# Moving a kernel's side work behind every second attention head

## The chip, the cores and the metric

One core of one Trainium2 chip. The metric is the device time of one execution in microseconds (us), lower is better. TensorE is written PE, its weight loads PEld, VectorE DVE, ScalarE ACT, GpSimd POOL and SyncE SP.

## The reference

A pre-layernorm block in fp32 over 8 batches of 256 tokens with 128 features: attention with 16 heads of width 8 and rotary embedding, then a mixture of 8 experts of hidden width 512, two per token, each with room for 384 token slots.

```python
x = x + attn(layernorm(x))        # q, k, v = h @ W.T + b; rope(q), rope(k)
                                  # softmax(q k^T / sqrt(8)) v @ Wo.T + bo
x = x + moe(layernorm(x))
# moe: probs = softmax(h @ w_router); gate, eidx = top_k(probs, 2); gate /= sum(gate)
# pos = cumsum(one_hot(eidx)) - 1; a (token, choice) whose pos >= 384 is dropped
# expert_in[e, pos] = h[token]; out = relu(expert_in @ w1 + b1) @ w2 + b2
# y[token] = sum of gate * out over the token's two slots
```

## The kernel before

The attention runs as a software pipeline over steps s = -1 to 9, one batch a step, and each engine's program is written out by hand as a loop over steps and, in it, over the 16 heads h. Order between engines is kept by semaphores alone; each engine takes its instructions strictly in the order written.

`attend(s, h)` on TensorE issues four matmuls of 64 or 62 rows by 256 columns: two score products of batch s (L438), whose result ScalarE exponentiates (`probs`, L734, two PSUM banks in turn), and two of batch s+1 (L443), which VectorE reduces to row maxima (`reduce`, L950, three banks in turn). Batch s sits on one half of the partitions and batch s+1 on the other. The score product of head h waits for `probs` of head h-2, the maximum product for `reduce` of head h-3.

Between heads the other work of four batches is placed:

- for batch s+3: `project_qk` (L401 to 403), `rotate_qk` on VectorE (L933)
- for batch s+2: `project_swapped` (L401 to 403), which waits for `rotate_qk`; `rotate_swapped` on VectorE (L933); then `split_rope` on GpSimd (L265, L270, L272) and `move`, six transfers on SP (L314)
- for batch s+1: `project_v` (L421), `max_transpose` (L432) with `split_max` on GpSimd (L1251, L1252) before it, `copy_max` on ScalarE (L739) and `move_max` on SP (L322) behind it. The moved maxima are needed by heads 0 (first half) and 8 (second half) of the batch's scores
- for batches s and s-1: `values` (L475, 16 matmuls of 32 columns, four calls a batch), `copy_o`, `o_transpose` (L489), `normalise` (L964, L966), `on_transpose` (L496), `copy_on`, `project_out` (L506), `norm2_stats` (L974 to 982), `deviation2` on GpSimd (L1203, L1204), `shift_norm2` (L957)
- for batch s-2: `norm2` on ScalarE (L768), `xn2_transpose` (L525), `copy_xn2`, `router` (L531), `choose` on VectorE (L988 to 994, with the differences L992 and the one-hot rows L994), `positions` (L541 to 545), `place` (L1005 to 1021), and `dispatch` on GpSimd, four indirect transfers (L1242) to `rows`.

GpSimd takes in each step: `split_max` of the first half (after head 7's maximum), `dispatch(s-2)`, `deviation2(s-1)`, the residual sum, `split_max` of the second half, `split_x`, `split_rope`. The last attention step, s = 7, has places of its own (`at(s, head, last)` gives `last` there).

SP also loads the expert weights (steps 1 to 4, two experts a step) and fills `pairs` with zeros in four transfers of 512 KB, L349. Behind the steps, batch 7 is normalised, routed and placed alone, with `spin` (L385, matmuls on zeros whose result nobody reads) in TensorE's gaps. Then the 8 experts follow (L684 to 688 first product, L702 second). `gather(e)` (L673) transposes the rows of expert e, which SP loads when all dispatches have landed.

## Time and profile before

| | |
|---|---|
| median of 3 runs | 236.28 us (235.9 to 236.37) |
| the profiled execution | 236.45 us, span 234.6 us |
| busy in the span | PE 211.3 (90%), DVE 173.4 (74%), POOL 130.1 (55%), ACT 128.2 (55%) |
| chain that ended last | PE 64%, DVE 11%, DMA 7%, issue 6%, ACT 5%, POOL 4% |

The table's shares are of the whole span: the attention steps end near 158 us, batch 7 is routed until about 172 us, the experts' products end near 217 us, and the last sums take the rest. An engine's busy time counts the modelled length of each instruction; of instructions that follow each other, one starts before the modelled end of the other, so the distance between starts is what a piece of work takes from its engine.

### The profile page before, as it was taken

What the parts mean: (1) busy time and instruction counts of PE and PEld (TensorE: products, weight loads), DVE (VectorE), ACT (ScalarE), POOL (GpSimd) and SP (SyncE); (2) the same over time, 40 slices, a digit from 0 to 9 for tenths busy, and PEclk for the clock granted to TensorE, in tenths of its full rate; (3) what the DMA queues carried; (4) which work ended last, traced back from release to release, by engine and by line L of the source; (5) the groups of instructions that cost most, each with busy time, mean ns of one, the idle gap of its engine ahead of it and who ended that gap; (6) DMA issues with size and microseconds to landing.
All of it is one profiled execution on the core that took longest, in us unless ns stands there. A gap on an engine that the chain in (4) does not pass through costs nothing.

```text
span 234.6 us, 5269 instructions
## 1 busy us (share of the span) xinstructions
PE 211.3 (90%) x1800; PEld 146.7 (63%) x1806; DVE 173.4 (74%) x502; ACT 128.2 (55%) x272; POOL 130.1 (55%) x212
## 2 busy tenths in 40 slices
PE   7899988999999999998998989999897999999134
PEld 2455664666656757665655656555366999999022
DVE  5888897889999999998997992465542577775043
ACT  7343677677677776965777778672231244431001
POOL 5768677450837847847546073543562665675400
PEclk9999999999999999999999999999998899999857
DMA  6424173606427228249252041210007210111196
GB/s 219 109 76 145 54 274 102 165 9 187 126 72 228 71 72 225 74 118 276 77 178 87 6 135 42 75 38 23 4 0 205 81 57 34 36 59 47 36 333 201
DMA packets 28603, 25.58 MB, mean 109 GB/s; under 512 B 3443, under 2 KB 23945, under 8 KB 28576
## 3 DMA queue, kind: packets, MB, share of 16 engines
q1 hardware_dynamic: 24384, 18.27, 27.0%
q0 software_dynamic: 2240, 4.97, 6.1%
q10 hardware_dynamic: 1952, 1.99, 2.6%
q8 instruction: 15, 0.25, 0.4%
q14 instruction: 12, 0.10, 0.1%
HBM read 10.56 MB, written 8.64 MB: 82 GB/s over the span
## 4 chain that ended last, share of the span: by engine, by line
PE 64%; DVE 11%; DMA 7%; issue 6%; ACT 5%; POOL 4%; SPq 2%; POOLq 0%; DVEq 0%; ACTq 0%
PE bank L438 12%; PE bank L475 8%; PE bank L702 8%; PE bank L385 7%; DVE negmax L950 6%; PE bank L443 3%; PE bank L688 2%; PE bank L684 2%; POOL rows L1242 2%; PE bank L685 2%; PE bank L399 2%; DMA QK<-mT 2%; DMA P<-pairs 2%; PE bank L401 2%; ACT P L734 2%
## 5 line engine op out<-in xcount | busy, mean ns | idle before, releaser
L734 ACT ACTIVATE P<-bank 128x512 f32<-128x512 f32 x128 | 71.8, 593 | 29.1 <-PE bank L438 27.6
L950 DVE TENSOR_REDUCE negmax<-bank 128x2 f32<-128x512 f32 x128 | 82.3, 683 | 6.8 <-PE bank L443 6.3
L438 PE MATMUL bank<-QK 64*128 64x256 f32 x256 | 53.3, 314 | 3.4 <-ACT P L734 1.3
L443 PE MATMUL bank<-QK 62*128 62x256 f32 x256 | 53.0, 315 | 0.1
L438 PEld LDWEIGHTS bank<-QK 64*128 64x128 f32 x256 | 35.6, 185 | 22.3 <-issue 10.9
L1242 POOL DMA_INDIRECT rows<-pay,dest x32 | 32.1, 1003 | 21.7 <-issue 10.5
L443 PEld LDWEIGHTS bank<-QK 62*128 62x128 f32 x256 | 35.3, 185 | 3.5 <-issue 1.8
L475 PE MATMUL bank<-P,VA 128*32 128x256 f32 x512 | 34.3, 385 | 0.5 <-ACT P L734 0.4
L1352 POOL DMA_INDIRECT pairs<-P,token x24 | 23.5, 978 | 11.8 <-issue 4.9
L385 PE MATMUL bank<-idle 128*128 128x512 bf16 x76 | 23.4, 420 | 1.5 <-DVE one L1024 1.2
L702 PE MATMUL bank<-w2s,P 128*128 128x128 f32 x192 | 23.3, 276 | 0.1
L702 PEld LDWEIGHTS bank<-w2s,P 128*128 128x128 f32 x192 | 22.3, 192 | 0.5 <-DVE P L1146 0.5
L882 ACT ACTIVATE P<-bank,b1s 128x384 f32<-128x384 f32 x16 | 9.3, 582 | 22.6 <-PE bank L688 22.6
L475 PEld LDWEIGHTS bank<-P,VA 128*32 128x32 f32 x512 | 13.5, 109 | 9.8 <-ACT P L734 1.7
L1251 POOL TENSOR_SCALAR mparts<-negmax 128x16 fp32r<-128x16 f32 x16 | 3.3, 204 | 28.1 <-DVE negmax L950 28.1
L933 DVE SCALAR_TENSOR_TENSOR rot<-bank,W,C 128x256 f32<-128x256 f32 x32 | 13.9, 477 | 2.3 <-PE bank L399 1.1
L385 PEld LDWEIGHTS bank<-idle 128*128 128x128 bf16 x82 | 8.3, 105 | 10.9 <-issue 3.8
L1146 DVE TENSOR_SCALAR P<-bank,b1s 128x384 f32<-128x384 f32 x16 | 9.7, 615 | 6.7 <-PE bank L688 6.7
L684 PE MATMUL bank<-QK 128*128 128x384 f32 x32 | 12.0, 376 | 0.7 <-ACT QK L876 0.6
L688 PE MATMUL bank<-QK 128*128 128x384 f32 x32 | 11.7, 367 | 0.0
L759 ACT ACTIVATE P<-xin,shift,rstd 128x128 f32<-128x128 f32 x16 | 6.7, 482 | 9.2 <-DVE shift L925 9.2
L265 POOL TENSOR_TENSOR rope<-rot 128x512 f32<-128x512 f32 x7 | 8.9, 1273 | 4.5 <-DVE rot L933 4.5
(155 smaller groups left out, 362.8 us busy)
## 6 DMA issues: line engine op xcount, KB each, us to landing
QK<-parts SPq DMA_DIRECT2D x48, 128.0 KB
w1s<-w SPq DMA_DIRECT2D x8, 256.0 KB, 4.7
w2s<-w SPq DMA_DIRECT2D x8, 256.0 KB, 5.1
pairs<-blank SPq DMA_DIRECT2D x4, 512.0 KB
QK<-rows SPq DMA_DIRECT2D x9, 195.0 KB, 3.9
rows<-blank POOLq DMA_DIRECT2D x2, 780.0 KB, 4.6
xin<-x SPq DMA_DIRECT2D x8, 128.0 KB, 3.8
P<-pairs SPq DMA_DIRECT2D x4, 256.0 KB, 5.1
```

The lines of the kernel that those rows point to most:

```text
L385: mm(ps[:, 0:cols], idle[:, 0:128], idle[:, 0:cols], start=True, stop=True)
L438: return mm(score_ps[h % 2][:, T * t:T * t + T], q[head_rows(b), h, 1, 128 * t:128 * t + 128], q[head_rows(b), h, 0, :], start=True, stop= ...
L443: return mm(max_bank(b * HEADS + h)[:, T * t:T * t + T], q[used, h, 0, 128 * t:128 * t + 128], q[used, h, 1, :], start=True, stop=True)
L475: i = mm(pv_ps[32 * j:32 * j + 32, T * grp:T * grp + T], VA[:, b % 2, c + 32 * j:c + 32 * j + 32], P[:, (4 * n + j) % 8, T * t:T * t + T], ...
L684: mm(h, w1p[:, j, 0, cols], xeT[:, j, 0], start=True, stop=False)
L688: mm(h, w1p[:, j, 0, cols], xeT[:, j, 1], start=False, stop=True).then_inc(h_ps, 1)
L702: last = mm(ye[:, 128 * t:128 * t + 128], hT[:, c, 128 * t:128 * t + 128], w2s[:, e, c], start=(c == 0), stop=(c == CHUNKS - 1))
L734: fn(P[:, h % 8], score_ps[h % 2][:], ACT.Exp, scale=float(HD) ** -0.5).then_inc(prob_ok, 1)
L933: i = V.scalar_tensor_tensor(out=into[:, n], in0=ps[:, T * n:T * n + T], scalar=W[:, W_BIAS + first + n:W_BIAS + first + n + 1], in1=C[:, ...
L950: V.tensor_reduce(negmax[:, h // HALF, :, h % HALF], max_bank(g)[:].rearrange("p (t k) -> p t k", t=TILES), axis=AX.X, op=ALU.max, negate= ...
L1242: G.indirect_dma_start(out=rows, out_offset=bass.IndirectOffsetOnAxis(ap=dest[:, p, t, c:c + 1], axis=0), in_=pay[:, p, c, t], in_offset=N ...
L1352: G.indirect_dma_start(out=pairs, out_offset=bass.IndirectOffsetOnAxis(ap=token[:, e, t:t + 1], axis=0), in_=yg[:, e % 2, t], in_offset=No ...
```

## The change

In steps up to s = 6 TensorE does its other work only behind odd heads. ScalarE's and VectorE's programs move with it. `values(s-1, 3)` goes from head 1 to 3, `router` from 3 to 5, `project_v` from 4 to 5, `values(s, 0)` from 6 to 7 and ahead of `positions`, `o_transpose` from 8 to 9, `values(s, 1)` from 8 to 11, `on_transpose` from 10 to 11, `project_out` from 12 to 13, `project_qk` from 14 to 13. On VectorE `rotate_swapped` goes behind head 1's maximum, `choose` from 3 to 5, `place` from 5 to 7, `normalise` from 7 to 9, `norm2_stats` from 12 to 13. The zeros of `pairs` are written in steps 5 to 8. For batch 7 `place` computes the gates ahead of its wait for the positions and leaves out two updates that nobody reads. Three `spin` matmuls stand ahead of `gather(1)`.

```diff
-                if 4 <= s <= 7:
+                if 5 <= s <= 8:
...
-                    if h == 1 and live(s - 1):
+                    if h == at(s, 3, 1) and live(s - 1):
                         values(s - 1, 3)
...
-                    if h == 3 and live(s - 2):
+                    if h == at(s, 5, 3) and live(s - 2):
                         router(s - 2)
...
-                    if h == 4 and live(s + 1):
+                    if h == 5 and live(s + 1):
                         project_v(s + 1)
-                    if h == at(s, 6, 5) and live(s - 2):
+                    if h == 5 and s == BATCHES - 1:
                         positions(s - 2)
-                    if h == at(s, 6, 5) and live(s):
+                    if h == at(s, 7, 5) and live(s):
                         values(s, 0)
-                    if h == 8 and live(s - 1) and s < BATCHES - 1:
-                        o_transpose(s - 1)
-                    if h == at(s, 8, 10) and live(s):
-                        values(s, 1)
-                    if h == at(s, 10, 5) and live(s - 1):
-                        on_transpose(s - 1)
+                    if h == 7 and live(s - 2) and s < BATCHES - 1:
+                        positions(s - 2)
                     if h == 9 and live(s + 1):
                         max_transpose(0, s + 1)
-                    if h == at(s, 12, 7) and live(s - 1):
+                    if h == 9 and live(s - 1) and s < BATCHES - 1:
+                        o_transpose(s - 1)
+                    if h == at(s, 11, 10) and live(s):
+                        values(s, 1)
+                    if h == at(s, 11, 5) and live(s - 1):
+                        on_transpose(s - 1)
+                    if h == at(s, 13, 7) and live(s - 1):
                         project_out(s - 1)
...
-                    if h == 14 and live(s + 3):
+                    if h == 13 and live(s + 3):
...
+                    spin(bank[0], 3)
...
             def place(b):
...
-                dve.wait_ge(pos_ok, b + 1)
                 dve.wait_ge(e2_ok, b + 1)
                 dve.wait_ge(pay_ok, b + 1)
+                if b == BATCHES - 1:
+                    link(V.tensor_scalar(den[:], e2[:], 1.0, None, ALU.add))
+                    link(V.reciprocal(pay[:, p, 0, :, D:D + 1], den[:].unsqueeze(2)))
+                    V.tensor_tensor(pay[:, p, 1, :, D], pay[:, p, 0, :, D], e2[:], ALU.mult)
+                dve.wait_ge(pos_ok, b + 1)
...
+                if b == BATCHES - 1:
+                    link(V.tensor_reduce(slot[:], hit[:], axis=AX.X, op=ALU.add))
+                    V.tensor_scalar(over[:], slot[:], float(CAPACITY), float(NOWHERE), ALU.is_ge, ALU.mult)
+                    link(V.scalar_tensor_tensor(out=base[:], in0=besti[:, :, 0:TOPK], scalar=float(CAPACITY), in1=slot[:],
+                                                op0=ALU.mult, op1=ALU.add))
+                    V.tensor_tensor(dest[:, p], base[:], over[:], ALU.add).then_inc(slot_ok, 1)
+                    return
...
-                    if h == 0 and s >= 0 and live(s + 2):
+                    if h == 1 and s >= 0 and live(s + 2):
                         rotate_swapped(s + 2, psB)
-                    if h == 3 and live(s - 2):
+                    if h == at(s, 5, 3) and live(s - 2):
                         choose(s - 2)
...
-                    if h == 5 and live(s - 2):
+                    if h == at(s, 7, 5) and live(s - 2):
                         place(s - 2)
...
-                    if h == 7 and live(s - 1) and s < BATCHES - 1:
+                    if h == 9 and live(s - 1) and s < BATCHES - 1:
                         normalise(s - 1)
-                    if h == at(s, 12, 9) and live(s - 1):
+                    if h == at(s, 13, 9) and live(s - 1):
                         norm2_stats(s - 1)
```

ScalarE's copies move to the heads that fit: `copy_max` of the second half to 3, `copy_v` to 5, `exp_gap` to 6, `second_rows` to 7, `copy_on` to 11.

## Rows read from the trace of the kernel before

**Rows 1.** Busy time by window, step 3: length, PE, PEld, DVE, ACT, POOL, PEclk, DMA share, GB/s.

```profile
78.98:94.93 15.95, 15.70 (x173) 10.51 (x174) 15.40 (x48) 12.03 (x26) 11.28 (x20) 1.00 0.46 130
```

**Rows 2.** Timeline of TensorE, steps 1 and 2: start, length (us), engine, line, operation, tiles.

```profile
45.70 0.38 PE L401 MATMUL bank<-xparts,wparts 128*128 128x256 f32 x1
...
60.69 0.39 PE L401 MATMUL bank<-xparts,wparts 128*128 128x256 f32 x1
...
66.49 0.18 PE L541 MATMUL bank<-seen,every 128*128 128x8 bf16 x1 [0.38 <-DVE onehot L994]
...
71.06 0.38 PE L438 MATMUL bank<-QK 64*128 64x256 f32 x1
...
71.49 0.44 PE L496 MATMUL bank<-C,On 128*128 128x128 f32 x2
...
76.34 0.38 PE L438 MATMUL bank<-QK 64*128 64x256 f32 x1
...
77.01 0.38 PE L401 MATMUL bank<-xparts,wparts 128*128 128x256 f32 x1
...
77.91 1.07 PE L475 MATMUL bank<-P,VA 128*32 128x256 f32 x16
```

**Rows 3.** Timeline of VectorE, the closing L957 of steps 1 to 6, and step 3.

```profile
60.92 0.15 DVE L957 SCALAR_TENSOR_TENSOR shift<-mv,rstd 128x2 f32<-128x2 f32 x1
...
77.42 0.16 DVE L957 SCALAR_TENSOR_TENSOR shift<-mv,rstd 128x2 f32<-128x2 f32 x1
...
79.85 1.29 DVE L950 TENSOR_REDUCE negmax<-bank 128x2 f32<-128x512 f32 x2 [0.28 <-PE bank L443]
...
81.80 0.60 DVE L994 TENSOR_TENSOR onehot<-besti,C 128x32 bf16<-128x32 uint32 x1
...
93.37 0.15 DVE L957 SCALAR_TENSOR_TENSOR shift<-mv,rstd 128x2 f32<-128x2 f32 x1
...
126.25 0.16 DVE L957 SCALAR_TENSOR_TENSOR shift<-mv,rstd 128x2 f32<-128x2 f32 x1 [0.47 <-POOL rstd L1204]
...
141.22 0.16 DVE L957 SCALAR_TENSOR_TENSOR shift<-mv,rstd 128x2 f32<-128x2 f32 x1 [0.49 <-POOL rstd L1204]
```

**Rows 4.** Groups of instructions by line, VectorE: tiles, count, busy us, mean ns of one.

```profile
L992 DVE TENSOR_TENSOR gap<-best 128x2 f32<-128x2 f32 x8 | 3.2, 400 | 0.0
...
L994 DVE TENSOR_TENSOR onehot<-besti,C 128x32 bf16<-128x32 uint32 x8 | 1.9, 243 | 0.3
```

**Rows 5.** Timeline of GpSimd, step 3 and start of step 4.

```profile
81.73 0.63 POOL L270 TENSOR_SCALAR parts<-rope 128x512 fp32r<-128x512 f32 x1 [0.19 <-POOL rope L265]
...
87.15 1.07 POOL L1242 DMA_INDIRECT rows<-pay,dest  x1 [0.49 <-issue]
...
98.18 1.29 POOL L272 TENSOR_TENSOR parts<-rope,parts 128x512 fp32r<-128x512 f32 x1
```

**Rows 6.** Timeline of TensorE and VectorE, start of step 6.

```profile
127.38 0.44 PE L525 MATMUL bank<-C,pay 128*128 128x128 f32 x2 [0.55 <-ACT pay L768]
...
128.32 1.29 DVE L950 TENSOR_REDUCE negmax<-bank 128x2 f32<-128x512 f32 x2 [0.70 <-PE bank L443]
```

**Rows 7.** Timeline of SyncE's queue and TensorE, step 4 to 5.

```profile
104.05 0.68 SPq L322 DMA_DIRECT2D QK<-mT  x1
...
109.10 0.38 PE L438 MATMUL bank<-QK 64*128 64x256 f32 x1 [0.80 <-DMA QK<-mT]
```

**Rows 8.** Timeline of VectorE and GpSimd, placing of batch 7.

```profile
167.63 0.25 DVE L1005 TENSOR_TENSOR hit<-onehot,bank 128x16 f32<-128x16 bf16 x2 [0.45 <-PE bank L545]
...
169.00 0.15 DVE L1021 TENSOR_TENSOR pay<-pay,e 128x2 f32<-128x2 f32 x1
...
169.94 1.11 POOL L1242 DMA_INDIRECT rows<-pay,dest  x1 [1.47 <-DVE pay L1021]
```

**Rows 9.** Busy time by window around expert 1's start; columns as in the first group.

```profile
177.60:178.69 1.09, 0.14 (x3) 0.01 (x1) 0.56 (x1) 0.00 (x0) 0.00 (x0) 1.00 1.08 292
...
180.50:183.70 3.20, 3.20 (x10) 3.12 (x11) 0.93 (x2) 1.28 (x3) 1.24 (x8) 0.50 0.88 247
```

More of the change, by code:

```diff
@@ L349, in _ @@
                     sp.dma_start(
-                        pairs[0:PAIRS, :].rearrange("(p r) d -> p r d", r=PER_PART)[:, n * (s - 4):n * (s - 4) + n],
+                        pairs[0:PAIRS, :].rearrange("(p r) d -> p r d", r=PER_PART)[:, n * (s - 5):n * (s - 5) + n],
                         blank[:, 0:1, 0:D].to_broadcast([128, n, D])).then_inc(pairs_set, 16)
@@ L832, in _ @@
                         copy_xn2(s - 2)
-                    if h == 2 and live(s):
+                    if h == at(s, 3, 2) and live(s):
                         copy_max(1, s)
@@ L836, in _ @@
                         copy_o(s - 1)
-                    if h == 4 and live(s + 1):
+                    if h == 5 and live(s + 1):
                         copy_v(s + 1)
-                    if h == at(s, 4, 3) and live(s - 2):
+                    if h == at(s, 6, 3) and live(s - 2):
                         exp_gap(s - 2)
@@ L843, in _ @@
                         norm1(7)
-                    if h == at(s, 6, 4) and live(s - 2):
+                    if h == at(s, 7, 4) and live(s - 2):
                         second_rows(s - 2)
-                    if h == 10 and live(s - 1) and s < BATCHES - 1:
+                    if h == 11 and live(s - 1) and s < BATCHES - 1:
                         copy_on(s - 1)
```

## The prediction

> **What bounds the kernel now.** I read the page's busy shares first, then the busy time by window for each attention step, then the timelines of TensorE, VectorE and GpSimd side by side, and last the waits. The reader should see in [rows 1] that in a middle step of 15.95 us TensorE counts 15.70 us busy and VectorE 15.40. Both are nearly full, so relief of TensorE alone is worth only what VectorE can follow. The page cannot say more, since it averages steps with different limits.
>
> TensorE, step 1 to 2: from one project_swapped to the next the distance is 14.99 us in step 1 and 16.32 in step 2 [rows 2]. One head's four products alone, between two other pieces, take 71.06 to 71.49, 0.43 us; two heads together take 76.34 to 77.01, 0.67 us [rows 2]. The second head of a pair costs 0.24 instead of 0.43: a saving of 0.19 for every lone head that gets a partner. A step has ten groups of heads now (pairs 0/1, 2/3, 5/6, 7/8, 11/12, 13/14 and lone 4, 9, 10, 15), eight afterwards. One real wait stands in it, 0.38 us before positions for the one-hot rows [rows 2].
>
> VectorE: I measure a step from one closing L957 to the next, since it is the last thing VectorE does for it. Step 3 takes 93.37 - 77.42 = 15.95, and 0.28 of that is waiting for TensorE at head 2's maximum. L994 takes 0.60; the eight of them take 1.93 together, 0.19 for each of the others, so 0.41 is too much [rows 3, 4]. What is left, 15.95 - 0.28 - 0.41 = 15.26, is VectorE's own work: the **floor** of a full step. Two maxima in a row take 1.29 with their tail, some 0.6 each from start to start [rows 3].
>
> **The change, part by part.**
>
> *Fewer groups on TensorE.* Four lone heads become two pairs: 2 x 0.19 = 0.4. Pieces that now stand next to each other (project_swapped with xn2_transpose, router with project_v, max_transpose with o_transpose, project_out with project_qk) save about 0.1 each at the joint, less one joint lost (max_transpose with router): 0.3. Sum 0.7 a step. Of step 2's 16.3 some 0.9 is waiting (0.38 is shown, the rest is smaller), so TensorE's work falls from 15.4 to 14.7, below VectorE's floor of 15.26. From here VectorE is the bound in steps 2 to 6, and what counts is where it starves.
>
> The Trainium skill, TensorEngine Tiling (Key Properties), says that a change of tiling mode drains TensorE. Counting by that alone, values' 32-column products are a mode too, and the changes fall from 24 to 19 a step; at the 0.1 that a joint costs here this would be 0.5, against the 0.7 from the rows. Neither alters who is the bound.
>
> *Step 0, about -0.5.* TensorE is already light here. VectorE now reduces head 1 before rotate_swapped, and the chain from head 7's maximum through GpSimd's split of the weights to project_qk(3) starts some 0.5 earlier. Bounds 0 and 1.2.
>
> *Step 1, about -1.05.* No choose, place or dispatch yet, so VectorE's floor is near 13.1 (15.26 less these two pieces, about 0.9 and 1.3) and TensorE bounds. It needs 14.99 - 0.6 of small waits - 0.7 = 13.7, plus about 0.2 of a wait behind head 9 for the maxima's split: 13.9. Bounds -0.5 (only half the joints) and -1.9 (VectorE's floor).
>
> *Steps 2 to 6, about -1.15.* Three effects.
>
> (a) xn2_transpose now stands directly behind project_swapped, without values(s-1, 3) in between, which covered it with 1.0 us (L475 lasts 1.07 [rows 2]). In step 6, which has no project_swapped, the row shows what comes: after L957 at 126.25 the transposition starts at 127.38, 1.13 later, TensorE waits 0.55 and VectorE starves 0.70 at head 2 [rows 3, 6]. Queued behind it are heads 2 and 3 and all that follows, and ScalarE's copy_xn2, which stands ahead of its exponential of head 2. In steps 2 to 5 VectorE has heads 0, 1 and the rotation (0.6 + 0.6 + 0.8 = 2.0) to do meanwhile, and head 2's maximum is ready at 1.13 + 0.37 + 0.57 = 2.07: it starves 0.1 only. In step 6 it has 1.2 and starves 0.85.
>
> (b) Behind heads 2 and 3 now stand values (1.0) and max_transpose (0.32). Pair to pair TensorE takes 0.67 + 1.32 = 1.99 and VectorE 1.2, and no backlog is left from (a): it starves 0.78 at head 4 in each step. From there choose (0.9) and place (1.3) give TensorE room, and it stays ahead to the end of the step; positions now finds the one-hot rows ready.
>
> (c) L994's 0.60 us end with GpSimd's L270, which runs 81.73 to 82.36 [rows 3, 5]; in steps 2, 4 and 5 the difference L992 is lengthened likewise: the eight of it take 3.2 us [rows 4] where 0.14 each would be 1.1, and 1.9 of the excess falls in these three steps. choose now comes some 5.3 us after L957, its two operations at 5.9. GpSimd's three rope instructions follow its dispatch at a fixed distance (87.15 to 98.18 + 1.29, 12.3 us [rows 5]), dispatch follows place by about 0.8, and place now ends 7.5 us before L957: the last of them ends about 5.6 after L957. choose just misses them.
>
> The Trainium skill, SBUF — State Buffer (Who interferes with whom), says that a VectorE instruction with two SBUF inputs is blocked by a GpSimd instruction that reads SBUF, for its whole length. The rows agree: the end times coincide. By that rule a miss by 0.3 us is luck, and a hit costs up to the 1.28 us of L272.
>
> So a full step takes 15.2 + 0.1 + 0.78 = 16.1. Steps 2 to 4: 48.3. Step 5 has no rotate_qk (0.79 less) but waits 0.15 for GpSimd's deviation: 15.45. Step 6 has neither rotation: 13.65 + 0.85 + 0.78 + 0.15 = 15.4. Together 79.15, against 141.22 - 60.92 = 80.30 now [rows 3]. Step 6 loses 0.45; steps 2 to 4 are near even; step 5 wins 1.5, of which 1.0 is the next item.
>
> *Zeros a step later.* Head 0 of step 5 waits 0.80 for the maxima (SP issues at 104.05, TensorE goes on at 109.10), and VectorE, with the rotation behind it, loses about 1.0 [rows 7]. The zeros of step 4 follow on the same queue, behind 1 MB of weights. I can't tell from the trace whether the zeros or the weights delay the 16 KB, but in the changed order the copy is issued about 0.7 earlier in the step, and the margin is then enough with either. This gain is inside the 1.15. Bounds 0 and 1.0. Moved to steps 7 and 8, two fills go out back to back near 145 us, where SP's next transfer is 10 us off: nothing.
>
> Bounds for steps 2 to 6 together: -6 (no starving, no port waits) and +2.1 (port waits of 2.3 and the 1.0 remain).
>
> *place for batch 7, -0.5.* From the hits at 167.63 to the end of the gates at 169.15, and GpSimd starts its transfers at 169.94 [rows 8]. Five of eleven instructions leave this path (two updates, three for the gates, which run while VectorE waits 0.45 for the positions). That takes 0.65 off and the gates may push the hits by 0.1. The placing matmuls of expert 0 and the load of expert 1 both hang on it. Bounds 0.3 and 0.65.
>
> *Three spins, -1.45.* TensorE waits for expert 1's rows from 177.6 to 178.69, and after that and one more short gap the granted clock is 0.50 from 180.5 to 183.7 (1.2 instead of 2.4 GHz): ten matmuls of 0.32 instead of 0.175 [rows 9]. The spins (0.21 each, 0.64) lie inside the 1.1 wait, so they cost nothing, and fill over half of it. Without that cover they would cost 0.64. Everywhere else in the routing, where spins fill such gaps, the clock stays at full. Bounds 0 and 1.5.
>
> **Sum:** 0.5 + 1.05 + 1.15 + 0.5 + 1.45 = 4.65 off the profiled 236.45: 231.8. The median of the runs is 0.17 below the profiled one: **231.6 us**.
>
> **Rivals.**
>
> *The clock falls all the same.* The spins leave a gap on each side of the transpositions. Then 233.1. For it: the row shows a fall though 0.55 us of matmuls stood in the gap; against it: the gaps filled elsewhere.
>
> *The port waits stay.* choose hits GpSimd's rope instructions in the steps 2 to 5, 2.3 us in all. Then 233.9; with the clock low too, 235.4.
>
> *TensorE stays ahead of VectorE.* If values behind head 3 does not starve it, because L957 comes late for another reason and a backlog is left, up to 0.78 x 5 = 3.9 more is gained: 227.7. Against it: nothing in the order leaves VectorE a backlog behind xn2_transpose.
>
> *Slower: the uncovered xn2_transpose.* The whole step then turns on place, dispatch, deviation, L957, norm2. L957 can't come before the end of place + 0.8 + 6.2 [rows 3, 5], 87.15 to 93.37. VectorE reaches it after 7.5 now; if dispatch starts 1.5 us later than I reckon, each of five steps waits 0.9 and more. From 0.93 a step on it eats the 4.65; at 1.2 the time is 237.7. Against it: GpSimd starts 0.94 behind the last instruction of place [rows 8], and its split of the maxima is done by then.
>
> **How the numbers follow.** Forecast (230.3 to 232.5) 0.42; clock low 0.24; port waits, with or without the clock 0.15; TensorE ahead 0.08; slower 0.08; some mixture near no change 0.03. The range takes in the first three and reaches down into the fourth: 229.3 to 235.4. A difference under 0.2%, 0.5 us, is not to be told from none. Faster 0.88, same 0.04, slower 0.08.
>
> **What would show it.** Pairs at 0.67 everywhere and no lone head up to step 6; VectorE idle of about 0.8 in front of head 4 and under 0.2 in front of head 2 (0.85 in step 6); TensorE waiting for L768 at L525 in steps 3 to 6; L957 to L957 near 16.1, 16.1, 16.1, 15.45, 15.4; L992 and L994 short; no wait for the moved maxima in front of head 0; about 1.8 from batch 7's hits to GpSimd's first transfer; clock 1.00 between the experts' start and their end. The prediction fails if steps 2 to 4 are well off 16.1 or the clock row is wrong.

## The result and the profile after

The change made the kernel slower, by 0.9%. The median went from 236.19 us to 237.89 us (six executions each; 234.69 to 236.59 before, 237.29 to 240.26 after), a ratio of 1.0093 with a 95% interval of 1.0052 to 1.0134. The forecast was 231.6 us. The profiled execution took 237.29 us, with a span of 235.5 us, against 236.45 and 234.6. Some executions of every kernel take some per cent longer, at a lower mean granted clock; the ratios leave them out, and the profiled execution of e13 is such a one, so the table of the experiments has no steps for it.

First the steps, from one closing shift of VectorE to the next (this instruction was L957 and is L960 now). Busy time by window: length, then PE, PEld, DVE, ACT, POOL, granted clock, DMA share, GB/s. The kernel after:

```profile
60.81:77.58 16.77, 16.09 (x181) 10.97 (x180) 15.61 (x48) 12.62 (x27) 10.89 (x18) 1.00 0.46 138
77.58:93.92 16.34, 15.25 (x173) 10.22 (x172) 15.19 (x49) 11.97 (x26) 11.17 (x19) 1.00 0.43 124
93.92:110.74 16.82, 15.53 (x175) 10.56 (x174) 15.65 (x48) 12.28 (x27) 11.11 (x19) 1.00 0.42 125
110.74:126.93 16.19, 14.61 (x165) 9.37 (x163) 14.96 (x47) 12.11 (x26) 9.54 (x15) 1.00 0.39 117
126.93:144.01 17.08, 14.96 (x154) 9.30 (x155) 13.79 (x44) 12.25 (x26) 6.79 (x14) 0.90 0.18 50
sum 83.20, PE 76.43 PEld 50.42 DVE 75.20 ACT 61.23 POOL 49.51; mean PE 15.29 PEld 10.08 DVE 15.04 ACT 12.25 POOL 9.90
```

The same stretches of the kernel before, their sum:

```profile
sum 80.30, PE 75.81 PEld 50.13 DVE 75.29 ACT 60.24 POOL 49.03; mean PE 15.16 PEld 10.03 DVE 15.06 ACT 12.05 POOL 9.81
```

VectorE did the same work in both, 75.2 and 75.3 us. What grew is its idle time, from 5.0 to 8.0 us. Where it lies, the timeline of VectorE shows (answers to [rows 3, 6]):

```profile
60.81 0.49 DVE L960 SCALAR_TENSOR_TENSOR shift<-mv,rstd 128x2 f32<-128x2 f32 x1
...
65.29 1.29 DVE L953 TENSOR_REDUCE negmax<-bank 128x2 f32<-128x512 f32 x2 [0.70 <-PE bank L443]
...
77.58 0.15 DVE L960 SCALAR_TENSOR_TENSOR shift<-mv,rstd 128x2 f32<-128x2 f32 x1
...
81.62 1.29 DVE L953 TENSOR_REDUCE negmax<-bank 128x2 f32<-128x512 f32 x2 [0.69 <-PE bank L443]
...
93.92 0.63 DVE L960 SCALAR_TENSOR_TENSOR shift<-mv,rstd 128x2 f32<-128x2 f32 x1
...
98.44 1.29 DVE L953 TENSOR_REDUCE negmax<-bank 128x2 f32<-128x512 f32 x2 [0.70 <-PE bank L443]
...
101.97 0.25 DVE L1012 TENSOR_TENSOR hit<-onehot,bank 128x16 f32<-128x16 bf16 x2 [0.18 <-PE bank L545]
...
110.74 0.62 DVE L960 SCALAR_TENSOR_TENSOR shift<-mv,rstd 128x2 f32<-128x2 f32 x1
...
128.99 1.29 DVE L953 TENSOR_REDUCE negmax<-bank 128x2 f32<-128x512 f32 x2 [0.70 <-PE bank L443]
132.34 1.29 DVE L953 TENSOR_REDUCE negmax<-bank 128x2 f32<-128x512 f32 x2 [2.06 <-PE bank L443]
...
144.01 0.16 DVE L960 SCALAR_TENSOR_TENSOR shift<-mv,rstd 128x2 f32<-128x2 f32 x1
```

The starving at head 4 is there as forecast, 0.70 in each step. Two things were not forecast: the shift itself takes 0.49 to 0.63 in three of the steps instead of 0.15 (those that close steps 1, 3 and 4, so that the time counts in steps 2, 4 and 5), and in step 6 the second idle stretch is 2.06. The timeline of TensorE has the reason for the second (answers to [rows 2, 6, 7]):

```profile
60.40 0.38 PE L438 MATMUL bank<-QK 64*128 64x256 f32 x1 [0.70 <-DMA QK<-mT]
...
62.36 0.44 PE L525 MATMUL bank<-C,pay 128*128 128x128 f32 x2 [0.32 <-ACT pay L771]
...
112.33 0.44 PE L525 MATMUL bank<-C,pay 128*128 128x128 f32 x2 [1.08 <-ACT pay L771]
...
128.05 0.44 PE L525 MATMUL bank<-C,pay 128*128 128x128 f32 x2 [1.15 <-ACT pay L771]
...
129.09 1.93 PE L475 MATMUL bank<-P,VA 128*32 128x256 f32 x16
130.95 0.60 PE L432 MATMUL bank<-C,mparts 128*16 128x128 f32 x2
```

values takes 1.93 at 129.09 where it took 1.07 [rows 2], and the transposition of the maxima 0.60 instead of 0.39. The granted clock falls to half speed (1.2 instead of 2.4 GHz) at about 129.1 us, behind the 1.15 of waiting, and is back at full at about 132.5. Busy time by window of the kernel after, columns as above:

```profile
126.00:129.00 3.00, 1.74 (x18) 1.14 (x16) 2.23 (x6) 2.39 (x6) 2.28 (x7) 1.00 0.10 31
129.00:132.00 3.00, 3.00 (x26) 1.22 (x24) 1.28 (x2) 1.41 (x3) 0.00 (x0) 0.51 0.00 0
```

The wait of 1.08 at 112.33 in the same execution left the clock at full.

What lengthens the shift shows on GpSimd: add_residual (L1232) starts just before the shift of 93.92 and ends when it ends, at 94.5.

```profile
93.79 0.74 POOL L1232 TENSOR_TENSOR xbias<-xin,attn_bias 128x256 f32<-128x256 f32 x1
```

choose did come free of GpSimd's rope, against [rows 4], where the difference had 400 ns and the one-hot rows 243:

```profile
L997 DVE TENSOR_TENSOR onehot<-besti,C 128x32 bf16<-128x32 uint32 x8 | 1.5, 192 | 0.3
...
L995 DVE TENSOR_TENSOR gap<-best 128x2 f32<-128x2 f32 x8 | 1.4, 179 | 0.0
```

Behind the attention the two small edits did what was reckoned. The hits of batch 7 are at 170.91 and the transfer starts 1.74 later, against 2.31 in [rows 8]; between the experts the clock stays full, against 0.50 in [rows 9]. Timelines of VectorE and GpSimd, then busy time by window, of the kernel after:

```profile
170.91 0.24 DVE L1012 TENSOR_TENSOR hit<-onehot,bank 128x16 f32<-128x16 bf16 x2
...
172.65 1.12 POOL L1256 DMA_INDIRECT rows<-pay,dest  x1 [0.97 <-DVE dest L1023]
```

```profile
181.35:185.25 3.90, 3.32 (x19) 2.75 (x20) 1.77 (x4) 1.73 (x4) 1.49 (x10) 1.00 1.00 268
```

From the gather to the next expert's product it is 3.90 (185.25 - 181.35), before it was 5.45 (184.14 - 178.69).

### The profile page after: what moved, and what is told of

Its sections match the earlier page's. It is cut to its first block, busy times and chain, and to the rows that moved or that the text cites. A ratio compares the mean times of both kernels' runs of the same rounds, so it can differ in the third digit from the quotient of the medians.

```text
span 235.5 us, 5272 instructions
## 1 busy us (share of the span) xinstructions
PE 208.8 (89%) x1802; PEld 144.9 (62%) x1809; DVE 172.5 (73%) x500; ACT 128.7 (55%) x272; POOL 130.1 (55%) x212
## 4 chain that ended last, share of the span: by engine, by line
PE 51%; DVE 17%; issue 8%; DMA 8%; POOL 6%; ACT 5%; SPq 2%; POOLq 0%; ACTq 0%; DVEq 0%
PE bank L438 9%; PE bank L704 8%; PE bank L475 8%; DVE negmax L953 6%; PE bank L385 4%; DVE rot L936 3%; DMA P<-pairs 3%; PE bank L443 3%; POOL rows L1256 2%; PE bank L686 2%; PE bank L690 2%; PE bank L687 2%; DMA QK<-mT 2%; PE bank L531 2%; ACT pay L771 2%
## 5 line engine op out<-in xcount | busy, mean ns | idle before, releaser
L438 PE MATMUL bank<-QK 64*128 64x256 f32 x256 | 51.8, 313 | 4.5 <-DVE negmax L953 1.8
L443 PE MATMUL bank<-QK 62*128 62x256 f32 x256 | 51.8, 314 | 0.1
L475 PE MATMUL bank<-P,VA 128*32 128x256 f32 x512 | 35.1, 393 | 0.0
L385 PE MATMUL bank<-idle 128*128 128x512 bf16 x78 | 24.0, 418 | 1.5 <-DVE one L1038 1.2
L704 PE MATMUL bank<-w2s,P 128*128 128x128 f32 x192 | 23.3, 276 | 0.1
L686 PE MATMUL bank<-QK 128*128 128x384 f32 x32 | 11.4, 358 | 0.7 <-ACT QK L879 0.6
L690 PE MATMUL bank<-QK 128*128 128x384 f32 x32 | 11.0, 343 | 0.0
```

What stands on the lines that cost most here:

```text
L385: mm(ps[:, 0:cols], idle[:, 0:128], idle[:, 0:cols], start=True, stop=True)
L438: return mm(score_ps[h % 2][:, T * t:T * t + T], q[head_rows(b), h, 1, 128 * t:128 * t + 128], q[head_rows(b), h, 0, :], start=True, stop= ...
L443: return mm(max_bank(b * HEADS + h)[:, T * t:T * t + T], q[used, h, 0, 128 * t:128 * t + 128], q[used, h, 1, :], start=True, stop=True)
L475: i = mm(pv_ps[32 * j:32 * j + 32, T * grp:T * grp + T], VA[:, b % 2, c + 32 * j:c + 32 * j + 32], P[:, (4 * n + j) % 8, T * t:T * t + T], ...
L686: mm(h, w1p[:, j, 0, cols], xeT[:, j, 0], start=True, stop=False)
L690: mm(h, w1p[:, j, 0, cols], xeT[:, j, 1], start=False, stop=True).then_inc(h_ps, 1)
```

## The experiments

All ratios are to the kernel before, run on the same chip. The table has the profiled executions: the first closing shift, the five steps that follow, the sixth shift, all in us.

```
kernel                     1st shift  steps 2 to 6                      6th shift  ratio (95%)
before                       60.92    16.50 15.95 15.93 16.95 14.97     141.22    1
after                        60.81    16.77 16.34 16.82 16.19 17.08     144.01    1.0093 (1.0052 to 1.0134)
e1 side changes alone        60.89    16.52 15.93 17.11 16.11 14.98     141.54    0.9944 (0.9910 to 0.9978)
e2 values back               61.12    16.23 15.98 16.38 15.96 15.02     140.69    0.9961 (0.9923 to 0.9999)
e3 add_residual last         60.89    16.73 16.33 16.34 15.71 15.74     141.74    0.9995 (0.9959 to 1.0030)
e4 spins in the gap          61.00    16.66 16.34 16.80 16.21 15.74     142.75    1.0078 (1.0040 to 1.0116)
e5 = e2 and e3               61.35    16.13 16.08 16.13 15.53 15.01     140.23    0.9905 (0.9874 to 0.9936)
e6 e5, maxima before rows    61.57    16.12 16.28 16.29 15.82 16.29     142.37    1.0117 (1.0065 to 1.0170)
e7 before, spins alone       60.90    16.50 15.95 17.65 16.11 14.96     142.07    0.9984 (0.9952 to 1.0017)
e8 e5, old zeros             61.06    16.19 16.08 16.14 15.45 15.06     139.98    0.9937 (0.9900 to 0.9974)
e9 e5, weights split early   62.63    16.18 16.13 16.93 15.34 15.03     142.24    0.9996 (0.9954 to 1.0038)
e10 e5, maxima by ScalarE    61.11    16.13 16.14 16.12 15.31 15.03     139.84    0.9916 (0.9882 to 0.9950)
e11 = e9 and e10             60.49    16.08 16.13 16.13 15.33 15.01     139.17    0.9929 (0.9898 to 0.9959)
e12 half a regrouping        62.57    23.26 23.27 23.89 23.11 23.60     179.70    1.1668 (1.1612 to 1.1725)
e13 regrouping alone            -     -                                    -      1.0133 (1.0080 to 1.0186)
e14 e1, maxima by ScalarE    65.44    17.00 17.31 17.32 16.51 15.31     148.89    1.0305 (1.0244 to 1.0366)
e15 after, maxima by ScalarE 60.91    16.67 16.33 16.81 16.15 15.73     142.60    1.0046 (1.0000 to 1.0092)
```

**e1: the side changes alone.** The old order of heads, with the later zeros, the shorter place of batch 7 and the spins:

```diff
-                if 4 <= s <= 7:
+                if 5 <= s <= 8:
...
+                if b == BATCHES - 1:
+                    link(V.tensor_scalar(den[:], e2[:], 1.0, None, ALU.add))
...
                 if e == 0:
+                    spin(bank[0], 3)
                     gather(1)
```

> The kernel before with the three side changes alone (zeros a step later, the shorter place of batch 7, the three spins behind expert 0's second product) and the old order of heads. My theory: the regrouping of heads is the loss (about +3.2 us up to batch 7's norm2), and the side changes give what the trace of after shows of them: -0.5 for place (5.58 us from norm2 to the hits' transfer instead of 6.07) and -1.5 for the clock between the experts (3.90 us from the gather to the next product instead of 5.45); the zeros -0.0 to -1.0. Sum: 233.5 to 234.3, ratio 0.988 to 0.992. Rival: the moved zeros or place themselves carry the loss (two fills back to back near 148 us, or zeros in the way of batch 7's weights): then this kernel is at 235.5 or above.

It came to 234.55 us, a little above the 233.5 to 234.3 that were expected. The side changes gain 1.3 us; the loss is in the regrouping. That was measured directly by e13.

**e2: values back in front of the transposition.**

```diff
-                    if h == at(s, 3, 1) and live(s - 1):
+                    if h == 1 and live(s - 1):
                         values(s - 1, 3)
```

> The kernel after, with only values(s-1, 3) put back behind head 1, ahead of xn2_transpose. Theory: the transposition of norm2's rows is covered again, TensorE's waits of 0.9 to 1.15 us for L771 go, VectorE no longer starves by 0.7 at head 4 (5 x 0.7 = 3.4 us), and the granted clock does not fall in step 6 (another 1.2 to 1.5). Part of it comes back elsewhere, as the port-like lengthening of the closing shift stays (0.5 a step): 233.5 to 235, ratio to the kernel before 0.988 to 0.995. Rival 1: the loss is elsewhere (steps 0 and 1, the shift, the later order of pieces), and this move gives under 0.5: 237.4 or above. Rival 2: values ahead of the transposition delays head 2 by as much as it did before: starving moves from head 4 to head 2, total unchanged within 1 us, 237 +- 0.5.

235.05 us, 1.3% under the kernel after. The theory holds in its mechanism: TensorE has no wait of 0.1 or more for L771 in steps 3 to 6, the four maxima of heads 2 to 5 run in one piece, and the step of 17.08 is 15.02. Timeline of VectorE in e2:

```profile
79.73 2.49 DVE L953 TENSOR_REDUCE negmax<-bank 128x2 f32<-128x512 f32 x4 [0.25 <-PE bank L443]
```

The 0.70 at head 4 is gone and 0.25 at head 2 is back (0.45 and 0.70 in steps 5 and 6). The ratio, 0.9961, is just above the 0.988 to 0.995 that were expected. That is the second rival's move of the starving, but smaller in all steps save the last.

**e3: add_residual out of the shift's way.**

```diff
-                if live(s):
+                if live(s) and s in (0, BATCHES - 1):
                     add_residual(s)
...
                     split_x(s + 4)
+                if 1 <= s <= BATCHES - 2:
+                    add_residual(s)
```

> The kernel after, with GpSimd's add_residual of steps 1 to 6 put behind its split of the weights, so that it doesn't run at the time of VectorE's closing shift. Theory: the shift takes 0.62 us in steps 3 and 4 and 0.49 in step 1 because GpSimd's addition runs at the same time; with it away the shift takes 0.14 to 0.2 and the kernel gains 0.4 in each of 3 steps, 1.0 to 1.3 us: about 236.7. If the shift is short but the time unchanged within 0.4, TensorE or the later starving took the gain. Rival: the shift is long for another reason (it stays at 0.6): no change, 237.9. Second rival: the split of the weights, now ahead, is lengthened or the residual comes late for project_out's users: slower, 238.5 or above.

The shift is short again; the next row is from VectorE's timeline in e3, where the kernel after has 0.63:

```profile
93.95 0.15 DVE L960 SCALAR_TENSOR_TENSOR shift<-mv,rstd 128x2 f32<-128x2 f32 x1
```

The steps that were 16.82 and 16.19 are 16.34 and 15.71, 0.48 less each, as expected. Step 2 gave nothing, against the expectation: it is 16.73 without the 0.34 of its long shift, and was 16.77. The time fell more than expected, by 1.0% (236.25 us against 237.89); between the two profiles the rest is step 6, 15.74 instead of 17.08. There TensorE still waits 1.16 for L771, and the clock stays at 1.00 all the same:

```profile
127.00:130.00 3.00, 2.87 (x36) 1.77 (x36) 1.66 (x3) 2.40 (x6) 0.68 (x1) 1.00 0.01 3
```

So a gap of this length may cost the clock in one profile and not in another. And step 6 is not the rest between the medians. No profiled execution with a mean granted clock of 0.973 or more has a low clock between 20 and 216 us; three of the six executions of the kernel after have such a mean, and their median is 237.57 us, against 238.22 for the other three. What gives e3 the second microsecond is open.

**e4: spins in the gap.**

```diff
                     if h == 1 and live(s - 2):
+                        if 3 <= s <= BATCHES - 2:
+                            pe.wait_ge(x1_ok, s - 1)
+                            spin(psC, 4, T)
                         xn2_transpose(s - 2)
```

> The kernel after, with four spin matmuls of 256 columns ahead of xn2_transpose in steps 3 to 6, in the gap in which TensorE waits for the normalised rows. Theory: in step 6 the granted clock falls because TensorE stands idle there for 1.15 us (idle from 126.9), and values of 1.07 takes 1.93 and VectorE is idle 2.06 instead of 0.7; with the gap filled the clock stays at 1.00 and the time falls by 1.2 to 1.5: 236.5. In steps 3 to 5 no change, as the gap is of 1 us and the spins of about 0.5. Rival: the fall comes from a longer stretch of light work and not from this gap: clock still falls, 237.9. Second rival: the spins delay the transposition where the wait is short: slower by 0.1 to 0.5 a step, up to 239.

In the profile the clock is full in step 6 and the step 15.74, as the theory said; but e3 and e15 have the same step without spins, so this doesn't show that the spins did it. The time, 1.0078, can't be told from that of the kernel after.

**e5: both corrections.**

> The kernel after with both corrections: values(s-1, 3) back behind head 1, and GpSimd's add_residual of steps 1 to 6 behind its split of the weights. Alone the first brought 1.3% of the kernel's time and the second 1.0%. Theory: they are two losses on the same VectorE that meet at one place. The first takes away the starving (0.7 at head 4, five times) and the low clock of step 6; the second the lengthened shift (0.47 in each of steps 3 and 4, 0.34 in step 1), and alone it also took the low clock away (no second below 1.00 before the merges), which both can't gain twice. So both: 3.1 + 1.0 to 1.3 = 4.1 to 4.4 below the kernel after, ratio to the kernel before 0.990 to 0.992, batch 7's norm2 (last shift) at 162.4 to 162.9. Rival: with the transposition covered TensorE or the landing of the maxima takes what the shift gives back: ratio 0.995 to 0.997, last shift at 163.5 or later.

233.97 us, 0.9905: by the ratios 4.4 us under the kernel after, and it beats the kernel before. The two corrections together take off 1.9%, where alone they took 1.3 and 1.0. Not all of the gain over the kernel before is the regrouping's: the side changes alone have 0.9944 (e1), and the intervals of e1 and e5 overlap. So the time doesn't show that the mended regrouping is worth anything; in the profiles steps 2 to 6 take 78.88 in e5 and 80.65 in e1. What is left over shows in VectorE's and GpSimd's timelines of e5: choose now comes 0.6 to 0.7 earlier against the rope, and its difference runs into the end of L272.

```profile
82.84 0.62 DVE L995 TENSOR_TENSOR gap<-best 128x2 f32<-128x2 f32 x1
```

```profile
82.17 1.28 POOL L272 TENSOR_TENSOR parts<-rope,parts 128x512 fp32r<-128x512 f32 x1
```

L272 ends at 83.45 and the difference at 83.46. Of a full step of 16.1, 0.48 is this, 0.26 starving, and 15.3 to 15.4 are work: the collision that the regrouping avoided came back with the correction.

**e6: the maxima ahead of the rotated rows on SyncE.**

```diff
+                if live(s + 1):
+                    move_max(0, s + 1)
                 if s >= 0 and live(s + 2):
                     move(s + 2)
-                if live(s + 1):
-                    move_max(0, s + 1)
```

> As the kernel with both corrections, and SyncE issues the maxima of the next batch (16 KB) ahead of the six transfers of the rotated rows. In the kernel after they were ready at 54.34 and 103.63 and issued at 55.67 and 104.71, behind six issues of 0.67 each, and TensorE waited for their landing 0.21 at 45.31 and 0.70 at 60.40. Theory: the issue comes 1.1 us earlier, the waits of 0.2 to 0.7 at head 0 of steps 0, 1 and 4 go, and steps 0 and 1 give part of the 1.5 that I had reckoned: 0.5 to 1.2 us below the kernel with both corrections. Rival: the landing is set by what else moves (1 MB of weights a step), not by the issue: the waits stay within 0.2 and the time within 0.3. Second rival: the rotated rows come 0.7 later and project_qk's results of the step after wait: slower.

The second rival: 238.57 us, 2.1% over e5. TensorE now waits for the rows at the first heads of the next batch's products, 0.32, 0.33, 0.44 and then 1.56 us at 126.56.

**e7: the spins alone, on the kernel before.** The last hunk of e1 and nothing else.

> The kernel before with the three spins behind expert 0's second product and nothing else. Theory: the granted clock falls between the experts only in the executions with a mean clock of 0.971 or less (18 of 35 of the kernel before), not in those with 0.974 to 0.984; the spins keep it at 1.00 in all. So the gain is 1.5 in half of them: mean 0.7 to 0.8 below before (ratio 0.997), nearly no execution at 0.971, and nothing gained against before's own executions of 0.978. Rival: the fall happened in every execution and the spins give 1.5 in all (ratio 0.9935). Second rival: the spins take time of their own: ratio 1.000.

236.02 us, 0.9984: the expected 0.997 lies in the interval, and so does no gain at all (1.000); the 0.9935 of the full 1.45 does not. The kernel before, over 102 executions beside these experiments, has a mean granted clock of 0.971 or less in 46 (median 236.3 us) and more in 56 (234.6 us). The execution profiled before the prediction was one of the 46. With the spins 3 of 11 are at 0.971 or less, where nearly none was expected, and none of 11 in e1. The other 8 of e7 have a median of 235.5 us, a microsecond more than the 234.5 of such executions of the kernel before in the same series, so this part of the theory missed, and why is open. Nor does a mean clock say where the clock was low. The profiled execution of e10 has 0.971 too, with the spins in place; its low stretch lies where batch 6 is routed (busy time by window, columns as above):

```profile
155.00:158.00 3.00, 3.00 (x36) 1.26 (x40) 1.20 (x9) 1.25 (x4) 0.33 (x1) 0.50 0.34 83
```

So it isn't shown in how many executions of the kernel before the clock falls between the experts; it does in the one profiled. The profile of e7 shows one more thing. Its instructions are the same as before's up to the experts, yet the wait for the maxima is not the 0.80 at 109.10 of [rows 7], but this, on TensorE:

```profile
93.64 0.38 PE L438 MATMUL bank<-QK 64*128 64x256 f32 x1 [1.31 <-DMA QK<-mT]
```

**e8: e5 with the zeros where they were.**

> The kernel with both corrections, with the zeros back in steps 4 to 7. In the old order of heads the later zeros moved the step from shift to shift from 15.93 and 16.95 (steps 3 and 4 on) to 17.11 and 16.11: a wait for the maxima at 92.84 in place of that at 109.10. Theory: the zeros don't matter, as the maxima's transfer waits behind the weights and not behind zeros: within 0.4 of the kernel with both corrections, either sign. Rival (my prediction): the zeros behind the weights of step 4 cost up to 1.0 at head 0 of step 5: 0.5 to 1.0 slower.

0.9937 against 0.9905; the intervals overlap, and step for step the profiles agree within 0.1. No effect of the zeros shows.

**e9: the weights split in the lead-in.**

```diff
                 if s == 0:
-                    split_weights()
                     split_x(SPLIT)
...
+                if s == -1:
+                    split_weights()
                 if s >= -1 and live(s + 3):
                     split_rope(pool, G, s + 3)
```

> The kernel with both corrections, and GpSimd splits the weights (0.62 + 1.29) ahead of the rotation of batch 2 in the lead-in step, where it stands idle for 1.5 us, instead of in step 0. It asks what bounds step 0. I had reckoned 0.5 for it, by an earlier start of this chain; TensorE waits 0.83 for xparts at 42.49 and then 0.54 for the landing of the maxima at 45.65. Theory: the landing (issued at about 41.9, landed at 45.65) is the later of the two, so the wait of 0.83 goes and the one for the maxima grows by about as much: the first shift stays at 61.0 to 61.4 and the time within 0.3. Rival: GpSimd's chain is the bound, and the first shift and the end come 0.8 earlier.

The wait of 0.83 for xparts is gone and the one for the maxima is 1.64 instead of 0.54, as the theory said. The profile can't be compared by its first shift: it was 1.1 us late by head 2 of the lead-in already, ahead of the edit. The time was 0.9% over e5, more than the theory allows. Its profile has further waits for the maxima, 0.23 at 61.75 and 0.97 at 94.80; e11 has the same edit, no such wait and not this loss, but whether the waits are the whole of it is open.

**e10 and e11: ScalarE issues the maxima's copy;** e11 with the weights split early too.

```diff
                 fn(mT[:, half], psB[0:2 * HALF, 0:T], ACT.Copy).then_inc(mT_ok, 1)
+                if half == 0:
+                    act.wait_ge(q_set[b // 2 % 2], 2)
+                    act.wait_ge(k_set[b // 2 % 2], 2)
+                    act.wait_ge(mT_ok, 2 * b + 1)
+                    act.dma_start(qk_tile(b)[head_rows(b).stop - MAX_ROWS:head_rows(b).stop, 0:HALF, 0].bitcast(fp32),
+                                  mT[:, 0].bitcast(fp32)).then_inc(max_in[0], 16)
```

> The kernel with both corrections, and ScalarE, which writes the transposed maxima of the next batch, also issues their copy (half 0), so that they don't stand behind SyncE's six issues of the rotated rows. The rows' issues keep their time. Theory: the copy is issued 1.0 to 1.3 us earlier in each step, the waits of 0.2 to 0.8 at head 0 go (they come in one or two steps of each execution), and the time falls by 0.3 to 1.0, with a smaller spread from execution to execution. Rival: ScalarE's issue delays its exponentials and takes back what the landing gives, or the landing depends on the traffic and not on the time of issue: the time stays or rises by up to 1.

> Both of the last two edits. Theory: if the landing of the maxima is what holds step 0, then only both together bring the first shift forward: 60.2 to 60.7 instead of 61.0 to 61.4, and the time is 0.5 below the better of the two. Rival: step 0 is bound by something else again (TensorE's own work, 15 us between the maxima), and the first shift stays at 61.

No wait for the maxima is left in either profile, and the steps are even. e10 has 233.34 us and e11 232.99, the lowest medians of all; their ratios (0.9916, 0.9929) can't be told from e5's. e11's first shift is at 60.49, inside the theory's range.

**e12 and e13: the regrouping alone.** e12 took over the new heads on TensorE and ScalarE, but by a slip left VectorE's pieces behind their old ones; e13 moves them all. What e13 has over e12, in VectorE's loop:

```diff
-                    if h == 0 and s >= 0 and live(s + 2):
+                    if h == 1 and s >= 0 and live(s + 2):
                         rotate_swapped(s + 2, psB)
-                    if h == 3 and live(s - 2):
+                    if h == at(s, 5, 3) and live(s - 2):
                         choose(s - 2)
-                    if h == 5 and live(s - 2):
+                    if h == at(s, 7, 5) and live(s - 2):
                         place(s - 2)
...
```

> The kernel before with the regrouping of heads alone: old zeros, old place, no spins. It measures the regrouping by itself. Theory: the side changes give what the kernel of the side changes alone showed (ratio 0.9944, 1.3 us) here too, the regrouping the rest, so that this is at 1.0093 / 0.9944 = 1.015, about 239.6 (238.8 to 240.4): +3.5 us, from the uncovered transposition of norm2's rows, the lengthened shift and the low clock of step 6. Rival: the side changes interact with it (the later zeros hurt the regrouped order): then this is near the kernel after, 1.007 to 1.010.

> The kernel before with the regrouping of heads alone, this time on all engines, VectorE's too (the run before had left VectorE's pieces behind their old heads): old zeros, old place, no spins. Theory: the regrouping costs what the side changes don't bring: 1.0093 / 0.9944 = 1.015, 239.0 to 240.5, with the first shift near 61, the sixth near 144, as in the kernel after. Rival: the side changes carry nothing in the regrouped order, so that this is at 1.007 to 1.010.

e12 took 274.86 us: with the engines in different orders each step is 23.3 instead of 16, and TensorE's clock falls in every one. It says nothing on the regrouping. e13, 238.28 us and 1.0133, does: the regrouping alone costs 3.1 us (1.9 to 4.4 by the interval). With the 1.3 that e1 gains this gives 1.0076, and the kernel after has 1.0093, which is the same within the intervals.

**e14 and e15: ScalarE's issue without the corrections,** in the old order (on e1) and in the kernel after.

> The old order of heads with the three side changes, and ScalarE issues the copy of the next batch's maxima. It asks whether the regrouping, once mended, is worth anything at all. Theory: with the waits for the maxima (0.5 to 1.3 in one step of each execution) gone this comes to 0.989 to 0.992, the same as the mended regrouping (0.9905 to 0.993): VectorE bounds the full steps in both, and the pairs give nothing. Rival: the regrouping's lighter TensorE is worth the 0.4 to 0.6 of step 1 and more: this stays at 0.993 or above. Second rival: the old order had no loss at the landing beyond chance: 0.9944 again.

> The kernel after, and ScalarE issues the copy of the next batch's maxima; nothing else mended. Theory: it takes the waits of 0.21 and 0.70 at head 0 of steps 0 and 1 away, so the first shift comes at 60.3 to 60.6 and the time falls by 0.4 to 1.0 (1.005 to 1.008), while the starving behind the transposition, the lengthened shift and mostly the low clock stay. Rival: TensorE's and VectorE's other waits take it back: 1.009.

e14 is 3.6% slower than e1. ScalarE's issue stands ahead of its exponentials of lone heads there, and TensorE waits for a bank of scores; timeline of ScalarE, then TensorE, of e14:

```profile
76.24 0.62 ACTq L743 DMA_DIRECT2D QK<-mT  x1
```

```profile
77.56 0.38 PE L436 MATMUL bank<-QK 64*128 64x256 f32 x1 [0.60 <-ACT P L733]
```

Such a wait, 0.60 to 0.63, stands in each of the steps 2 to 5. But more than half of the loss is earlier: the first shift is at 65.44, 4.55 later than in e1. In step 0 TensorE waits 1.12 behind the issue (40.64, 0.62), and then its clock is at half from about 43.1 to 50.0 us; timeline and busy time by window of e14:

```profile
41.96 0.38 PE L436 MATMUL bank<-QK 64*128 64x256 f32 x1 [1.12 <-ACT P L733]
```

```profile
44.00:47.00 3.00, 3.00 (x18) 2.11 (x22) 2.14 (x4) 1.17 (x2) 0.00 (x0) 0.50 0.49 136
```

In e10 the same issue (70.07, 0.62) falls into 0.77 us in which ScalarE waits for the next pair, and costs nothing there. So my theory that both orders come to the same fell: with this issue the pairs are worth something, they give ScalarE its slack in one piece. How much of the 3.6% is the clock alone no run separates. e15 lies 0.5% under the kernel after, with intervals that overlap, and in the profile not by the landing: without the wait of 0.70 TensorE waits 0.91 for norm2 (L771 in the kernel after, L775 here) instead of 0.32, the first shift stays at 60.91, and steps 2 to 5 are the same within 0.1. What differs in its profile is step 6, with the clock at full.

## Why the prediction was wrong

The step that failed is the sum of steps 2 to 6, forecast as 79.15 us and measured as 83.20. It put at nothing GpSimd's addition over the closing shift (1.0 us in the time, by e3) and the clock behind the wait that the moved values left uncovered (1.34 in the profiled execution), and it took 1.4 too little for small waits and work. A second one is steps 0 and 1, where a saving of TensorE's work was taken for a saving of time.

**TensorE's groups: right.** A pair takes 0.67 everywhere, TensorE is no longer the bound in steps 3 to 6, and VectorE's floor of 15.26 holds within 0.2 (e5: 16.13 less 0.48 and 0.25 is 15.40; step 3 of the kernel after: 16.34 less 0.69 and 0.18 is 15.47). From here the prediction had to count idle time, and there it missed.

**Steps 0 and 1: -1.55 forecast, -0.1 measured.** The first closing shift stands at 60.8 to 61.4 in the kernel before, in the one after and in e1 to e5, e8, e10 and e15, with the wait for the maxima and without; the earliest is e11's, 60.49. I let TensorE's work alone set the length of step 1. Its saving of 0.7 shows there as 0.6 (61.07 less 45.99 is 15.08 from one project_swapped to the next, of which 0.70 is the wait for the maxima: 14.4, against 14.99 [rows 2]), though 0.6 more of small waits should have gone with it. Instead TensorE waits 0.35 for ScalarE at 51.04, as a pair needs both banks of scores free, then 0.70 for the maxima, and where that wait is taken away (e15) 0.91 for L771 in place of 0.32. VectorE starves 0.74 at 53.05, behind values, which I had not looked at in these steps. Neither the landing (e15) nor the split of the weights (e9) holds them alone; both edits together (e11) give 0.4 against the kernel before. What holds the rest is open.

**Steps 2 to 6: -1.15 forecast, +2.90 measured** (83.20 against 80.30). The parts: (a) and (b), the starving, were right in place and size (0.69 to 0.70 for 0.78, and 0.70 for 0.85 in step 6). (c) was right too: choose just missed the rope's end. But I followed only the instructions of choose through that rule. The shift also has two inputs in SBUF, and the regrouping brought it under GpSimd's add_residual: 0.34, 0.48 and 0.47, together 1.3, of which e3 got the last two back, 1.0; step 2 kept its length. The Trainium skill, SBUF — State Buffer (Who interferes with whom), which the prediction cited for choose, says it of every such VectorE instruction; e3 agrees, with 0.63 turned into 0.15 by moving the addition alone. The other large part is the clock in step 6, 1.34 (17.08 against the 15.74 of e3 and e4). I priced the wait of 0.55 to 1.1 at the transposition as a wait only. This part belongs to the profiled execution; in at least three of the six executions of the kernel after the clock did not fall there (e3). The rest is 1.4: a wait of 0.18 for the positions in each step, which I took for covered, and work between the waits that I put too low, by 0.2 to 0.3 in steps 2 to 4 and 0.4 to 0.5 in steps 5 and 6 (step 5: 16.19 less 0.69, 0.18 and 0.47 is 14.85, where I had 14.4). Against it stand forecast waits of 0.1 at head 2 and 0.15 for the deviation that did not come.

**The slower rival had the right place and the wrong way.** It named the uncovered transposition, by a late dispatch. dispatch starts 0.94 behind the last instruction of place (87.29 against 86.35), near the 0.8 of the forecast; the loss came without it, through the starving, the shift and, in the profile, the clock. That the time came near this rival's is chance. At 0.08 a slower kernel was priced far too low: its cover removed was a change of 1 us of slack in each of five steps, and I had summed the known consequences only.

**Zeros: no gain shows.** The wait of 0.80 at 109.10 was a thing of one execution: the same instructions gave 1.31 at 93.64 (e7), and with the later zeros of e1 it was 0.51 at 92.84.

**place: -0.5 forecast, -0.49 measured** (5.58 from the last shift to the transfer, against 6.07).

**Spins: -1.45 forecast, -1.55 in the profile, but -0.4 by the ratio of e7,** which can't be told from nothing. I took the fall in the profiled execution for one in all. The mean clocks allow it in at most 46 of 102, and they don't say where a clock fell.

Together: -0.1, +2.9, +0.4 between the sixth shift and the eighth (23.06 against 22.65), -0.5 and -1.55 are +1.15, of which 0.9 is left at the end of the span of the two profiled executions. The medians lie 1.7 us apart, and by the ratio it is 2.2; what the profiled executions don't have of it is open.

## What to carry to other kernels

When pieces of work are moved together, take from the profile what each piece had covered, and leave the cover in place: one values call of 1 us put back in front of a transposition turned a loss of 0.9% into a gain of 0.4%, and with one GpSimd addition moved, of 1%. Both figures hold the 0.6% of the side changes. A rule on who blocks whom has to be run over every instruction whose time shifts, not over those one had looked at. And before a wait or a low clock of one profile is booked as a gain, it should be seen in more than one execution.

## What was not expected of the hardware

The landing of 16 KB behind a queue's other transfers varies enough to turn a wait of 0.80 us at 109.10 into one of 1.31 at 93.64 between two executions of the same instructions (the kernel before and e7). Steps 4 and 5, which hold these waits, differ by 1.7 and 0.8; the other steps repeat within 0.02. The granted clock fell behind a wait of 1.15 us in one profiled execution and did not behind 1.16 and 1.14 in two others (e3, e15), nor behind 1.08 in the same execution. The Trainium skill, TensorE: Matmul & The Clock Gate (Part 1), has it that the throttle's count runs free of the kernel, so that one kernel meets it differently from run to run. The three profiles fit that; they are of three kernels, and differ in other things too. And two orders that disagree are far worse than either: with VectorE's pieces left behind their old heads every step took 23.3 us instead of 16.
